# Local attention layers: 64-row transposes in pairs, fixed PSUM banks, another order of work

## The chip, the cores and the metric

The kernel runs as one program on one core of a Trainium2 chip. The metric is device time in microseconds (us). All tensors of the part that changes are fp32.

## The reference

A small language model is computed for 2 sequences of 1024 tokens with 256 channels: an embedding with two attentions, a quantised feed-forward, a mixture with a recurrence, and then six local layers. Only the local layers change. One of them is, cut to what matters:

```python
def attn_layer(x, Wqkv, qs, ksc, Wo):               # 16 heads of 64, window 64
    q, k, v = split(x @ Wqkv)
    q, k = l2norm(q) * qs, l2norm(k) * ksc
    q = q * cos * scale + rotate_half(q) * sin * scale
    k = k * cos / scale + rotate_half(k) * sin / scale
    # each window of 64 queries sees its own 64 keys and the 64 before them
    sim = einsum('bhwie,bhwje->bhwij', bq, look(bk)) * 8.0
    out = einsum('bhwij,bhwje->bhwie', softmax(where(mask, -max, sim)), look(bv))
    return out @ Wo
def ffn_layer(x, g, bln, W1, b1, W2, b2):           # 256 -> 2 x 682 -> 256
    a, gate = split(layernorm(x) * g + bln @ W1 + b1)
    return a * gelu(gate) @ W2 + b2
for i in range(6):
    x = attn_layer(shift_tokens(x), ...) + x
    x = ffn_layer(shift_tokens(x), ...) + x
```

`shift_tokens` moves the second half of the channels down by one token.

## The kernel before, in words

The local layers (`local_layers`) work on tiles of 128 tokens: 16 tiles a layer, 6 layers, 96 tiles in one unbroken sequence. Each engine has a list of jobs, its `step`, written out by hand, and runs it once for each tile, in order; a job names its lag, so in step t TensorE projects queries for tile t (`project(t0, "q", ...)`), keys and values for tile t-1, turns and scores tile t-2, weighs values for tile t-3, and does the feed-forward of tile t-5. The engines keep in step through semaphores alone. The steps of layers 1 to 4 stand in a loop.

What a tile goes through: `project` (six products of 128 x 512), `take_qk` (ScalarE, copies and squares), `sum_squares`, `cosines`, `add_sines`, `normalise` (VectorE) with `swapped` and `invert_norms` (GpSimd), `transpose_q` and `transpose_k` (TensorE, against an identity, into PSUM), `take_q` (VectorE) and `take_k` (ScalarE) back to SBUF, `scores` (TensorE, 64 x 64 tiles of the array, four side by side), `mask_scores` and `maxima` (VectorE), `exponentials` (ScalarE), `invert_sums` (VectorE), `normalise_probs` (GpSimd), `transpose_p`, `take_p` (half on VectorE, half on ScalarE), `weigh` (128 x 64 tiles, two side by side), `take_o`, `project_out`, `residual` (VectorE). Then the token shift: `shift_a` on SyncE's DMA queue moves a half tile down by one partition, and `moments(t4, 1)` on VectorE waits for it. After `standardise` and `transpose_xn` comes `ffn_in`, `gelu`, `gate`, `ffn_out` and `finish`.

A transpose of before takes 128 rows and 128 columns, four to a PSUM bank: 8 for the queries of a tile, 8 for the keys, 16 for the probabilities. PSUM: four banks go round among the wide jobs (`W_JOBS`), three among the transposes and small ones (`T_JOBS`), in the order of the list; bank 7 holds the two narrow sums. `area_free` makes TensorE wait until the bank's last job has been read.

SyncE's `step` loads the next layer's weights a piece at a time, each when the last reader of the old ones is done. Three of its jobs stand near the token shift: `load_qk(t0, 0)`, 1 MB, ahead of `shift_a` in the step in which a layer's first tile begins, waits for the last query projection of the layer before; `load_v`, 1 MB, at the end of that step, waits for the last value projection; `load_wo`, 1 MB, at the end of a step two later, waits for the last `project_out`. `load_norm`, small, waits for the last `take_xn`.

Of the kernel before, what the change touches and what calls it, by code (L numbers as in the profile page):

```python
# [12 lines left out]
P = 128  # L13
# [1943 lines left out]
def local_layers(c, spilled, ahead):  # L1957

    nc, ins = c.nc, c.ins
    with ExitStack() as ctx:  # L1960
# [61 lines left out]
        qt_done, kt_done, qt_taken, kt_taken = some("qt_done"), some("kt_done"), some("qt_taken"), some("kt_taken")  # L2022
# [3 lines left out]
        p_done, p_taken = some("p_done", 4), some("p_taken", 4)  # L2026
# [7 lines left out]
        W_JOBS = [("k", 0, 1), ("f", 2, 5), ("k", 1, 1), ("f", 0, 5), ("f", 1, 5), ("s", 0, 2), ("s", 2, 2), ("s", 1, 2), ("s", 3, 2), ("v", 1, 1), ("q", 0, 0), ("q", 1, 0), ("v", 0, 1)]  # L2034
        T_JOBS = [("x", 0, 0), ("qt", 0, 2), ("p", 0, 3), ("qt", 1, 2), ("kt", 1, 2), ("kt", 0, 2), ("p", 3, 3), ("p", 1, 3), ("p", 2, 3), ("o", 0, 3), ("o", 1, 3), ("xn", 0, 4)]
        W_BANKS, T_BANKS = 4, 3
        NARROW_JOBS = [("w2", 0, 5), ("wo", 0, 3)]
# [11 lines left out]
        def area_free(pe, jobs, kind, index, n, banks=1):  # L2049

            at = [(k, x) for k, x, _ in jobs].index((kind, index))
            t, back = n + jobs[at][2], 0
            for _ in range(8 * len(jobs)):
                at -= banks
                while at < 0:
                    at, back = at + len(jobs), back + 1
                k, x, lag = jobs[at]
# [8 lines left out]
        def bank_of(jobs, banks, first, kind, index, j):  # L2066

            at = [(k, x) for k, x, _ in jobs].index((kind, index))
            return c.PS[:, first + (len(jobs) * (j + jobs[at][2]) + at) % banks, :]

        def wide(kind, index, j):
            return bank_of(W_JOBS, W_BANKS, 0, kind, index, j)

        def turned(kind, index, j):
            return bank_of(T_JOBS, T_BANKS, W_BANKS, kind, index, j)

        def score_bank(q, j):

            return wide("s", q, j).rearrange("p (i k) -> p i k", i=4)
# [25 lines left out]
        with nc.Block() as block:  # L2105
# [162 lines left out]
            def _(pool):  # L2268
# [64 lines left out]
                def step(t, i, l):  # L2333
                    t2, t3, t4, t5, t6 = (stage(t, i, l, lag) for lag in (2, 3, 4, 5, 6))
                    if t3:
                        invert_norms(t3)
                    if t3:
                        swapped(t3, 1, 1)
                    if t3:
                        swapped(t3, 1, 0)  # L2340
                    if t2:
                        rotate_part(t2)
                    if t4:
                        normalise_probs(t4, 0)
                    if t4:
                        normalise_probs(t4, 1)
                    if t4:
                        normalise_probs(t4, 3)
                    if t4:
                        normalise_probs(t4, 2)  # L2350
                    if t5:
                        add_bias(t5)
                    if t2:
                        swapped(t2, 0, 0)
                    if t5:
                        invert_deviation(t5)
                    if t2:
                        swapped(t2, 0, 1)
                    if t6 and ends(t6):
                        add_residual(t6)  # L2360
# [3 lines left out]
            def _(pe):  # L2364
                def transpose_x(tile):
                    n, j, ly = tile
                    area_free(pe, T_JOBS, "x", 0, n, T_BANKS)
                    bank = turned("x", 0, j)
# [5 lines left out]
                def project(tile, kind, half):  # L2374
                    n, j, ly = tile
                    w = "qkv".index(kind)
                    area_free(pe, W_JOBS, kind, half, n, W_BANKS)
# [4 lines left out]
                    for k in range(DC):  # L2382
                        at = (j % 4) * P + 1 - k
                        rhs = (wqk[:, w, k, half * CH:(half + 1) * CH] if w < 2 else wv[:, k, half * CH:(half + 1) * CH])
                        mm = pe.matmul(wide(kind, half, j), xT[:, k, at:at + P], rhs, start=(k == 0), stop=(k == DC - 1))  # L2385
# [639 lines left out]
```

## Time and profile before

| | |
|---|---|
| median of 3 runs | 4024.27 us (4022.85 to 4025.42) |
| span of the profiled execution | 4021.8 us |
| TensorE (PE) busy | 3913.3 us, 97% |
| VectorE (DVE), ScalarE (ACT), GpSimd (POOL) busy | 2987.0, 2685.2, 2150.0 us |
| local layers | about 1180 to 4022 us |

The span goes from the first to the last instruction; a timed run is some 2.5 us longer than that. A busy share is an average over stages with different limits. PE's matmuls are pipelined: a row's duration covers a matmul's passage through the array, and what one costs in a row of many is the distance between starts. PEld is the weight load that goes ahead of each matmul.

### The profile page before, as it was taken

To read this page: it belongs to the slowest core of one execution; us is meant where nothing else is said; L and a number is where in the kernel's file an instruction comes from. 1 tells how busy PE (TensorE), PEld (TensorE's weight loads), DVE (VectorE), ACT (ScalarE), POOL (GpSimd) and SP (SyncE) were. 2 spreads that over 40 slices of the span, in tenths; PEclk is the share of its full clock that TensorE was granted. 3 is DMA by queue.
4 is the path that set the end of the run, shared out by engine and by line. 5 is a ranking of instruction groups with operands and counts; after the bars stand their busy time and mean duration, and the time that the engine had idled before them with its cause. 6 is when DMAs were issued, how large, how long until landed. Compare 5 with 4: busy or idle time off the path is not lost.

```text
span 4021.8 us, 95883 instructions
## 1 busy us (share of the span) xinstructions
PE 3913.3 (97%) x32396; PEld 2815.8 (70%) x32396; DVE 2987.0 (74%) x5305; ACT 2685.2 (67%) x7154; POOL 2150.0 (53%) x1351
## 2 busy tenths in 40 slices
PE   8999999999689999999999999999999999999998
PEld 4666546666346777777777777777777777777777
DVE  6888558886778777777777777777777777777775
ACT  3777537776647666677767667676766767666775
POOL 2000010000138777777777777777777777776764
PEclk8999989999799999999999999999999999999999
DMA  6111143220130001110012000120011100111110
GB/s 165 44 47 42 21 126 78 56 52 21 63 124 22 19 23 44 39 43 19 23 53 55 22 18 21 53 54 19 22 45 39 44 18 22 52 55 26 24 25 22
DMA packets 103125, 177.24 MB, mean 44 GB/s; under 512 B 27140, under 2 KB 61728, under 8 KB 102560
## 3 DMA queue, kind: packets, MB, share of 16 engines
q1 hardware_dynamic: 101920, 169.54, 15.7%
q8 instruction: 247, 4.05, 0.4%
q0 software_dynamic: 768, 2.10, 0.3%
q14 instruction: 190, 1.56, 0.1%
HBM read 94.77 MB, written 23.07 MB: 29 GB/s over the span
## 4 chain that ended last, share of the span: by engine, by line
PE 69%; POOL 0%; DVE 0%; issue 0%; ACT 0%; POOLq 0%; ACTq 0%; DVEq 0%
PE PS L2385 24%; PE PS L2489 11%; PE PS L2465 8%; PE PS L2504 7%; PE PS L2454 5%; PE PS L2426 5%; PE PS L2435 4%; PE PS L2405 2%; PE PS L2395 2%; PE PS L2493 1%; PE PS L2474 1%; PE PS L2371 1%; POOL rinv L2304 0%; DVE rot L2740 0%; POOL swp L2294 0%
## 5 line engine op out<-in xcount | busy, mean ns | idle before, releaser
L2385 PE MATMUL PS<-B,xT 128*128 128x512 f32 x2304 | 1055.2, 594 | 1.5 <-POOL hidden L2275 1.5
L2330 POOL TENSOR_TENSOR probs<-probs,prob_recip 128x512 f32<-128x512 f32 x384 | 569.1, 1484 | 394.3 <-DVE prob_recip L2769 394.3
L1014 DVE TENSOR_REDUCE maxima<-PS 128x1 f32<-128x512 f32 x1024 | 632.3, 680 | 110.9 <-PE PS L848 110.5
L2385 PEld LDWEIGHTS PS<-B,xT 128*128 128x128 f32 x2304 | 424.0, 191 | 384.0 <-issue 373.7
L978 ACT ACTIVATE probs<-PS 128x512 f32<-128x512 f32 x1024 | 520.2, 602 | 155.6 <-PE PS L862 155.0
L2294 POOL TENSOR_TENSOR swp<-raw,table 128x512 f32<-128x512 f32 x384 | 611.2, 1602 | 3.8 <-DVE ss L2711 3.7
L2640 ACT ACTIVATE probs<-probs,neg 128x128 f32<-128x128 f32 x1536 | 596.7, 401 | 7.1 <-DVE neg L2763 6.0
L2304 POOL TENSOR_TENSOR rinv<-ssm,power 128x32 f32<-128x32 f32 x96 | 524.5, 5463 | 3.1 <-DVE ssm L2718 2.3
L2489 PE MATMUL PS<-xnT,B 128*128 128x128 f32 x3840 | 475.4, 275 | 0.9 <-issue 0.9
L2489 PEld LDWEIGHTS PS<-xnT,B 128*128 128x128 f32 x3840 | 451.5, 192 | 2.2 <-issue 2.1
L848 PE MATMUL PS<-k_stack,q_stack 112*128 112x512 f32 (+1 forms) x1024 | 429.9, 441 | 8.0 <-PEq L715 5.2
L862 PE MATMUL PS<-q_stack,k_stack 128*128 128x512 f32 x1024 | 393.3, 415 | 2.1 <-ACT probs L978 2.1
L832 POOL COPY v_head<-B 128x256 f32 (+1 forms) x64 | 25.3, 404 | 685.9 <-PE PS L873 646.6
L2740 DVE TENSOR_TENSOR rot<-rot,rinv 128x1024 f32<-128x1024 f32 x192 | 334.2, 1740 | 30.1 <-POOL rinv L2304 30.1
L2465 PE MATMUL PS<-B,oT 128*128 128x256 f32 x1536 | 347.4, 379 | 0.6 <-DVE X L2836 0.6
L2465 PEld LDWEIGHTS PS<-B,oT 128*128 128x128 f32 x1536 | 291.6, 190 | 80.3 <-issue 44.5
L2754 DVE TENSOR_TENSOR probs<-PS,maskf 128x512 f32<-128x512 f32 x384 | 263.2, 686 | 110.2 <-PE PS L2454 110.0
L2748 DVE COPY qT<-PS 128x512 f32<-128x512 f32 x192 | 132.6, 691 | 275.1 <-PE PS L2395 275.0
L2631 ACT ACTIVATE oT<-PS 128x512 f32<-128x512 f32 x192 | 114.8, 598 | 298.3 <-PE PS L2454 298.3
L2588 ACT ACTIVATE raw<-PS 128x512 f32<-128x512 f32 x384 | 229.9, 599 | 124.6 <-PE PS L2385 111.8
L2640 ACT ACTIVATION_READ_ACCUMULATOR probs<-probs,neg 128x1 f32 x1536 | 307.2, 200 | 0.0
L2324 POOL TENSOR_TENSOR rstd<-vare,power 128x1 f32<-128x1 f32 x96 | 137.9, 1436 | 311.7 <-DVE vare L2808 311.7
(281 smaller groups left out, 7343.4 us busy)
## 6 DMA issues: line engine op xcount, KB each, us to landing
V_window<-V SPq DMA_DIRECT2D x180, 256.0 KB, 2.9
B<-in_L_ffn_Wqkv SPq DMA_DIRECT2D x18, 1024.0 KB, 5.6
B<-in_L_ffn_W SPq DMA_DIRECT2D x18, 640.0 KB, 4.7
q_stack<-spin_qk SPq DMA_DIRECT2D x128, 80.0 KB
k_stack<-spin_qk SPq DMA_DIRECT2D x128, 80.0 KB
tok_qk<-H SPq DMA_DIRECT2D x32, 256.0 KB
q_stack<-tok_qk SPq DMA_DIRECT2D x128, 64.0 KB, 2.7
k_stack<-tok_qk SPq DMA_DIRECT2D x128, 64.0 KB, 2.7
```

The costliest lines, as they stand in the source:

```text
L848: pe.matmul(SM(r, k), qs[0:KMAX, r, q * P:(q + 1) * P], ks[0:KMAX, r, half * CH:(half + 1) * CH], start=True, stop=True).then_inc(sm_done, 1)
L862: pe.matmul(ST(r, k), ks[:, r, (k // 2) * P:(k // 2 + 1) * P], qs[:, r, (k % 2) * CH:(k % 2 + 1) * CH], start=True, stop=True).then_inc(st ...
L978: act.activation(probs[:, k // 2, (k % 2) * CH:(k % 2 + 1) * CH], ST(r, k), ACT.Exp).then_inc(exp_done, 1)
L1014: dve.tensor_reduce(maxima[:, k // 2, k % 2:k % 2 + 1], SM(r, k), AX.X, ALU.max).then_inc(sm_maxed, 1)
L2294: pool.tensor_tensor(swp[:, w, :, a:a + LD // 2], raw[:, w, :, b:b + LD // 2], table[:, j % 2, 2 + w, a:a + LD // 2].rearrange("p (o d) -> ...
L2304: pool.tensor_tensor(rinv[:, :], ssm[:, :], power[:, :], ALU.pow).then_inc(S["inv_ready"], 1)
L2330: pool.tensor_tensor(view, view, psr[:, 4 * q:4 * q + 4].rearrange("p (h o) -> p h o", o=1) .to_broadcast([P, 4, P]), ALU.mult).then_inc(p ...
L2385: mm = pe.matmul(wide(kind, half, j), xT[:, k, at:at + P], rhs, start=(k == 0), stop=(k == DC - 1))
L2465: mm = pe.matmul(ATT, oT[:, j % 2, k * P:(k + 1) * P], wo[:, k, :], start=(k == 0), stop=(k == PAIRS - 1))
L2489: mm = pe.matmul(bank[:, at * P:(at + 1) * P], w1[:, w, k, f * P:(f + 1) * P], xnT[:, k, :], start=(k == 0), stop=(k == DC - 1), skip_grou ...
L2640: ins_ = act.activation(probs[:, h, :], src, ACT.Exp, bias=neg[:, h:h + 1], accum_out=psum_[:, h:h + 1])
L2740: dve.tensor_tensor(rot[:, w, :, :], rot[:, w, :, :], rinv[:, w * LH:(w + 1) * LH].rearrange("p (h o) -> p h o", o=1).to_broadcast([P, LH, ...
```

## The change

Queries, keys and probabilities are turned by transposes of 64 rows instead of 128: two for each block, one for rows 0 to 63 and one for rows 64 to 127, each with 64 columns of the identity, into two different PSUM banks. Queries and keys of a tile are turned in one job each, the probabilities in two jobs of 8 heads, so `transpose_q` has 16 instructions where there were 8, and so on. The copies out of PSUM are as many and as large as before but write pieces of 64. All seven shared banks are now assigned by a table (`JOBS`, last column), and every engine's `step` is reordered but SyncE's.

```diff
-        W_JOBS = [("k", 0, 1), ("f", 2, 5), ("k", 1, 1), ...
-        T_JOBS = [("x", 0, 0), ("qt", 0, 2), ("p", 0, 3), ...
-        W_BANKS, T_BANKS = 4, 3
+        JOBS = [("k", 0, 1, 5), ("k", 1, 1, 0), ("x", 0, 0, 1), ("f", 2, 5, 5), ...
...
-                def transpose_q(tile, half):
-                    n, j, ly = tile
-                    area_free(pe, T_JOBS, "qt", half, n, T_BANKS)
-                    bank = turned("qt", half, j)
+                def transpose_q(tile):
+
+                    n, j, ly = tile
+                    for v in range(2):
+                        area_free(pe, JOBS, "qt", v, n)
                     pe.wait_ge(rotated[0], n + 1)
-                    for i in range(4):
-                        pair = 4 * half + i
-                        mm = pe.transpose(bank[:, i * P:(i + 1) * P], rot[:, 0, 2 * pair:2 * pair + 2, :].rearrange("p h d -> p (h d)"), c.ident[:, :])
-                    mm.then_inc(qt_done[half], 1)
+                    pe.sem_inc(S["pe_settled"], 1)
+                    for pair in range(PAIRS):
+                        for v in range(2):
+                            rows = slice(v * WINDOW, (v + 1) * WINDOW)
+                            mm = pe.transpose(bank_of("qt", v)[:, pair * WINDOW:(pair + 1) * WINDOW],
+                                              rot[rows, 0, 2 * pair:2 * pair + 2, :].rearrange("p h d -> p (h d)"), c.ident[rows, rows])
+                    mm.then_inc(qt_done, 1)
...
+                    for i in range(8):
+                        for v in range(2):
+                            rows = slice(v * WINDOW, (v + 1) * WINDOW)
+                            mm = pe.transpose(bank_of("p", 2 * u + v)[:, i * WINDOW:(i + 1) * WINDOW], probs[rows, 8 * u + i, :], c.ident[rows, rows])
+                    mm.then_inc(p_done[u], 1)
...
-                def take_q(tile, half):
+                def take_q(tile, v):
                     n, j, ly = tile
-                    dve.wait_ge(qt_done[half], n + 1)
-                    wait(dve, s_done[half], n - 1)
-                    dve.tensor_copy(qT[:, j % 2, half * CH:(half + 1) * CH], turned("qt", half, j)).then_inc(qt_taken[half], 1)
+                    dve.wait_ge(qt_done, n + 1)
+                    for u in range(2):
+                        wait(dve, s_done[u], n - 1)
+                    dve.tensor_copy(qT[:, j % 2, :].rearrange("p (i t) -> p i t", i=PAIRS)[:, :, v * WINDOW:(v + 1) * WINDOW],
+                                    bank_of("qt", v).rearrange("p (i t) -> p i t", i=PAIRS)).then_inc(qt_taken[v], 1)
```

How the order moves, first on TensorE, one step from the x transposes (`PS<-ident,X`) to the scores (`PS<-kT,qT`). Before:

```order
L2371 MATMUL PS<-ident,X 128x128 x2
L2489 MATMUL PS<-xnT,B 128x128 x4
L2493 MATMUL PS<-xnT,w_tail 106x128 x2
L2395 MATMUL PS<-ident,rot 128x128 x4
L2385 MATMUL PS<-B,xT 128x512 x2
L2435 MATMUL PS<-ident,probs 128x128 x4
L2489 MATMUL PS<-xnT,B 128x128 x8
L2395 MATMUL PS<-ident,rot 128x128 x4
L2405 MATMUL PS<-ident,rot 128x128 x8
L2489 MATMUL PS<-xnT,B 128x128 x8
L2435 MATMUL PS<-ident,probs 128x128 x12
L2426 MATMUL PS<-kT,qT 64x128 x32
```

The same stretch of a step after, up to the first products with the values (`PS<-probs,V_window`), 15 more rows of which stand between them and the scores:

```order
L2364 MATMUL PS<-ident,X 128x128 x2
L2496 MATMUL PS<-xnT,B 128x128 x4
L2500 MATMUL PS<-xnT,w_tail 106x128 x2
L2496 MATMUL PS<-xnT,B 128x128 x8
L2442 MATMUL PS<-ident,probs 128x64 x16
L2391 MATMUL PS<-ident,rot 128x64 x16
L2496 MATMUL PS<-xnT,B 128x128 x8
L2405 MATMUL PS<-ident,rot 128x64 x16
L2442 MATMUL PS<-ident,probs 128x64 x16
L2461 MATMUL PS<-probs,V_window 64x64 x2
```

The transposes stand in two blocks now (first half of the probabilities with the queries, second half with the keys), twice as many instructions with half the columns; both key projections have moved ahead of the x transposes, and the scores behind the products with the values.

Then VectorE, from the residual (`A<-PS,X`) on. Before, the moments (`BN_STATS stats<-A`, the second of the two waits for the token shift) stand eleven rows behind it:

```order
L2784 TENSOR_TENSOR A<-PS,X 128x256
L2711 TENSOR_REDUCE ss<-swp 128x16
L2769 RECIPROCAL prob_recip<-prob_sums 128x4
L2734 TENSOR_TENSOR rot<-rot,swp 128x1024
L2748 COPY qT<-PS 128x512
L2769 RECIPROCAL prob_recip<-prob_sums 128x4
L2740 TENSOR_TENSOR rot<-rot,rinv 128x1024
L2774 COPY probs<-PS 128x512
L2769 RECIPROCAL prob_recip<-prob_sums 128x4
L2828 SCALAR_TENSOR_TENSOR hidden<-PS,b_347,hg 128x128
L2828 SCALAR_TENSOR_TENSOR hidden<-PS,b_347,hg 42x128
L2794 BN_STATS stats<-A 128x6 x2
```

And after:

```order
L2787 TENSOR_TENSOR A<-PS,X 128x256
L2740 TENSOR_TENSOR rot<-rot,rinv 128x1024
L2771 RECIPROCAL prob_recip<-prob_sums 128x4
L2797 BN_STATS stats<-A 128x6 x2
L2771 RECIPROCAL prob_recip<-prob_sums 128x4 x2
L2712 TENSOR_REDUCE ss<-swp 128x16 x2
L2831 SCALAR_TENSOR_TENSOR hidden<-PS,b_347,hg 128x128
L2831 SCALAR_TENSOR_TENSOR hidden<-PS,b_347,hg 42x128
L2805 BN_AGGR mv<-stats 128x2
L2776 COPY probs<-PS 128x8x64
L2749 COPY qT<-PS 128x8x64 x2
```

The moments have moved to three rows behind the residual, and the sums of squares (`ss<-swp`), a gate (`hidden<-PS`), the copy of the probabilities and both copies of the queries stand behind them. On TensorE the query projection now ends a step, where the value projection did, and `project_out` stands just ahead of it.

## Rows read from the trace of the kernel before

**Rows 1.** Busy time by stretch: PE, PEld, DVE, ACT, POOL; clock, DMA, GB/s.
```profile
1290.00:3927.00 2637.00, 2636.89 (x23398) 2004.61 (x23397) 1961.28 (x3420) 1838.66 (x5375) 1917.31 (x1090) 1.00 0.13 34
3927.00:4022.00 95.00, 82.24 (x773) 70.68 (x771) 50.00 (x109) 50.69 (x159) 42.70 (x34) 0.99 0.08 21
```

**Rows 2.** TensorE's timeline, one step: start us, us, line, out<-moving,weights, tile, shape, records.
```profile
2527.34 0.38 PE L2371 MATMUL PS<-ident,X 128*128 128x128 f32 x2
2527.56 1.06 PE L2489 MATMUL PS<-xnT,B 128*128 128x128 f32 x8
...
2531.04 0.60 PE L2435 MATMUL PS<-ident,probs 128*128 128x128 f32 x4
2531.48 1.95 PE L2489 MATMUL PS<-xnT,B 128*128 128x128 f32 x16
2533.27 0.60 PE L2395 MATMUL PS<-ident,rot 128*128 128x128 f32 x4
...
2536.36 1.47 PE L2435 MATMUL PS<-ident,probs 128*128 128x128 f32 x12
2537.77 1.98 PE L2426 MATMUL PS<-kT,qT 64*64 64x128 f32 x64
2539.67 0.34 PE L2454 MATMUL PS<-probs,V_window 128*64 128x64 f32 x4
2539.84 0.29 PE L2454 MATMUL PS<-probs,V 128*64 128x64 f32 x4
...
2541.47 0.29 PE L2454 MATMUL PS<-probs,V 128*64 128x64 f32 x4
2541.69 2.86 PE L2504 MATMUL PS<-B,hidden 128*128 128x256 f32 x12
2544.38 3.60 PE L2385 MATMUL PS<-B,xT 128*128 128x512 f32 x8
...
2549.75 3.62 PE L2465 MATMUL PS<-B,oT 128*128 128x256 f32 x16
2553.21 3.60 PE L2385 MATMUL PS<-B,xT 128*128 128x512 f32 x8
2556.64 0.38 PE L2371 MATMUL PS<-ident,X 128*128 128x128 f32 x2
```

**Rows 3.** Weight loads by shape, 1290 to 3900 us: count, busy us (overlaps once), mean ns.
```profile
L2435 PEld LDWEIGHTS PS<-ident,probs 128*128 128x128 f32 x1424 | 163.6, 141 | 47.7 <-issue 46.9
L2426 PEld LDWEIGHTS PS<-kT,qT 64*64 64x64 f32 x5696 | 154.5, 133 | 15.0 <-issue 15.0
L2454 PEld LDWEIGHTS PS<-probs,V 128*64 128x64 f32 x2848 | 144.6, 138 | 0.0
```

**Rows 4.** VectorE's timeline near two of a layer's weight loads.
```profile
2564.33 0.29 DVE L2794 BATCH_NORM_STATS2 stats<-A 128x6 f32<-128x128 f32 x1 [1.89 <-DMA A<-A]
2564.55 0.67 DVE L2748 COPY qT<-PS 128x512 f32<-128x512 f32 x1
2565.14 1.21 DVE L2711 TENSOR_REDUCE ss<-swp 128x16 f32<-128x1024 f32 x1
2566.26 1.12 DVE L2828 SCALAR_TENSOR_TENSOR hidden<-PS,b,hg 128x128 f32<-128x128 f32 x4
...
2621.42 0.30 DVE L2794 BATCH_NORM_STATS2 stats<-A 128x6 f32<-128x128 f32 x1 [0.34 <-DMA A<-A]
```

**Rows 5.** SyncE's issues of the two loads ahead of those shifts.
```profile
2555.33 0.38 SPq L2134 DMA_DIRECT2D B<-in_L_ffn_Wqkv  x1
2612.25 0.39 SPq L2141 DMA_DIRECT2D B<-in_L_ffn_Wo  x1
```

**Rows 6.** The tile A, which the token shift writes: its DMAs' time to landing.
```profile
DMA to landing us min/median/max: 4.2/4.2/7.8
```

**Rows 7.** TensorE's timeline in the first steps, a wait in brackets.
```profile
1202.36 0.66 PE L2395 MATMUL PS<-ident,rot 128*128 128x128 f32 x4 [2.75 <-DVE rot L2740]
```

**Rows 8.** Busy time by stretch just behind that wait, columns as in the first group.
```profile
1203.62:1207.04 3.42, 2.94 (x7) 1.23 (x5) 3.42 (x3) 1.73 (x4) 3.34 (x3) 0.50 0.08 25
```

More of the change, by code:

```diff
@@ L2047, in local_layers, with area_free @@
         LAST_LAG = 6
-        def area_free(pe, jobs, kind, index, n, banks=1):
-            at = [(k, x) for k, x, _ in jobs].index((kind, index))
-            t, back = n + jobs[at][2], 0
+        def area_free(pe, jobs, kind, index, n):
+            at = [(k, x) for k, x, _, _ in jobs].index((kind, index))
+            bank, t, back = jobs[at][3], n + jobs[at][2], 0
             for _ in range(8 * len(jobs)):
-                at -= banks
-                while at < 0:
+                at -= 1
+                if at < 0:
                     at, back = at + len(jobs), back + 1
-                k, x, lag = jobs[at]
+                k, x, lag, other = jobs[at]
+                if other != bank:
+                    continue
                 before = t - back - lag
@@ L2064, in area_free, with bank_of @@
                     return
[L2066 to L2075, printed above, removed]
+        def bank_of(kind, index):
+            return c.PS[:, [b for k, x, _, b in JOBS if (k, x) == (kind, index)][0], :]
         def score_bank(q, j):
-            return wide("s", q, j).rearrange("p (i k) -> p i k", i=4)
+            return bank_of("s", q).rearrange("p (i k) -> p i k", i=4)
         def steps(eng, step):
@@ L2399, in transpose_k @@
+                    mm.then_inc(qt_done, 1)
+                def transpose_k(tile):
                     n, j, ly = tile
-                    area_free(pe, T_JOBS, "kt", half, n, T_BANKS)
-                    bank = turned("kt", half, j)
+                    for v in range(2):
+                        area_free(pe, JOBS, "kt", v, n)
                     pe.wait_ge(rotated[1], n + 1)
-                    for i in range(4):
-                        pair = 4 * half + i
-                        mm = pe.transpose(bank[:, i * P:(i + 1) * P], rot[:, 1, 2 * pair:2 * pair + 2, :].rearrange("p h d -> p (h d)"), c.ident[:, :])
@@ L2406, in transpose_k @@
-                    mm.then_inc(kt_done[half], 1)
+                    pe.sem_inc(S["pe_settled"], 1)
+                    for pair in range(PAIRS):
+                        for v in range(2):
+                            rows = slice(v * WINDOW, (v + 1) * WINDOW)
+                            mm = pe.transpose(bank_of("kt", v)[:, pair * WINDOW:(pair + 1) * WINDOW],
+                                              rot[rows, 1, 2 * pair:2 * pair + 2, :].rearrange("p h d -> p (h d)"), c.ident[rows, rows])
@@ L2408, in scores @@
+                    mm.then_inc(kt_done, 1)
                 def scores(tile, u):
@@ L2484, in ffn_in @@
                     pe.wait_ge(S["w_1"], 64 * ly + 64)
-                    bank = wide("f", part, j)
+                    bank = bank_of("f", part)
                     for at in range(4 if part < 2 else 2):
@@ L2647, in gelu @@
                     wait(act, h_ready[part], n)
-                    bank = wide("f", (0, 2)[part], j)
+                    bank = bank_of("f", (0, 2)[part])
                     if part == 0:
@@ L2723, in cosines @@
                     dve.wait_ge(S[("raw_q", "raw_k")[w]], 2 * n + 2)
-                    for h in range(2):
-                        wait(dve, (qt_done, kt_done)[w][h], n)
+                    wait(dve, (qt_done, kt_done)[w], n)
                     dve.tensor_tensor(rot[:, w, :, :], raw[:, w, :, :],
@@ L2823, in gate @@
                     wait(dve, S["w2_done"], n - 1)
-                    bank = wide("f", part + 1, j)
+                    bank = bank_of("f", part + 1)
                     for f in (range(4) if part == 0 else (4, 5)):
```

259 lines of the change are left out of this document (127 added, 132 removed).

## The prediction

> **What bounds the kernel now.** I read the busy time by stretch first: in the steady part of the local layers TensorE is busy 2636.89 of 2637 us, while VectorE, GpSimd and ScalarE are busy 1961, 1917 and 1839 [rows 1]. TensorE waits for nobody there, so a microsecond taken from its work in a step is a microsecond of the step, as long as nobody makes it wait. Then TensorE's timeline for one step: from one pair of x transposes to the next it is 2556.64 - 2527.34 = 29.30 us [rows 2]. By 29.30 us, the other three engines have 21.8, 21.3 and 20.4 us of work in a step. Then the weight loads by shape [rows 3], and last VectorE and SyncE near a layer's loads [rows 4, 5], because the new order moves VectorE's wait for the token shift.
>
> **Transposes.** Four 128-row transposes take 2531.48 - 2531.04 = 0.44 us [rows 2], 0.109 us each; 32 a tile make 3.50 us. The change makes 32 pairs of them. No row shows an fp32 transpose of 64 rows. Bounds of a pair: not under 0.053 us, since 64 columns are half of the 128 that take 0.109; not over 0.109, the price of two halves one behind the other. The nearest row is the product with the values, also 64 moving columns in two tiles side by side, four records a row: 14 rows from 2539.84 to 2541.47, 0.116 us a row, 0.058 us a pair [rows 2]. That the halves of the rows can run and load together is shown by the scores, four 64 x 64 tiles of which two differ in the rows alone: 5696 loads of 133 ns are 757 us, yet cover 154.5, so almost five are under way at once [rows 3]. A load's length goes with what is loaded, not with the rows: 128 x 64 and 64 x 64 load in 138 and 133 ns; the transposes' 128 columns load in 141, not longer [rows 3]. So I take 0.058: 32 pairs are 1.86 us and save 1.64.
>
> One rule speaks against it. In the scores the next four loads begin while the products before them in the same tiles still run, else 16 rounds of load and product could not fit 1.90 us [rows 2, 3]. The Trainium skill, "TensorE: Matmul & The Clock Gate", Part 3, "The mechanism", says that a weight load overlaps running matmuls only when the row group differs. By it each half's load would stand behind its own product, a pair would cost about a whole transpose again, and the 1.64 us would be nothing; the scores' rows disagree, and I go by them.
>
> **Switches of tile shape.** Now there are three in a step. Ahead of the scores: 12 transposes take 1.41 us to the next row instead of 1.31, 0.10 over. Scores: 1.90 us against 16 x 0.109 = 1.75, 0.15 over. Values: 2.02 against 16 x 0.116 = 1.86, 0.16 over. The output product behind them: 2.69 against 12 x 0.216 (16 take 2553.21 - 2549.75 = 3.46), 0.10 over [rows 2]. Together 0.51, 0.17 a switch. After, the order has six: into the first block of transposes, back for a piece of the feed-forward, into the second block, then values, scores and back. Three more cost 0.51. Bounds: nothing, if the 64-row transposes and the products that follow hide it; 0.25 each.
>
> So a step is 29.30 - 1.64 + 0.51 = 28.17 us. In 96 tiles that is 108.5 us. 89 tiles lie in the saturated part (1424 loads at 16 a tile [rows 3]); in the tail TensorE is busy 82 of 95 us [rows 1], so of the other seven I count half: 104.5 us saved.
>
> **What costs nothing.** The copies out of PSUM are as many and as large; writing pieces of 64 is hidden as the other engines have 6 us and more to spare in 28.17. ScalarE's and GpSimd's new orders I lay beside TensorE's step with their durations and find every bank free in time, the tightest (second product with the values, key copies before the scores) by only some tenths. If that cover goes, the wait is paid in every step, 96 times.
>
> **Where VectorE's order costs.** Lay a new step out from its first key projection: two key projections 3.43, x 0.22, feed-forward pieces 1.34 and 1.79, probabilities and queries 0.47 each, feed-forward 1.79, three switches: the key transposes want to start at 10.0 us. One of their banks still holds the second half of the queries, so they wait for `take_q(t2, 1)`, and that now stands behind `moments(t4, 1)`, which waits for the token shift. Behind the shift VectorE must do the moment 0.22, two sums of squares 2 x 1.12, a gate 0.56, two copies 2 x 0.59 [rows 4] and three small ones, 4.5 us in all: the shift may come at 5.5 at the latest.
>
> In an ordinary step `project_out` ends at 28.17 - 1.72 = 26.45, `residual` at 27.1; the shift lands 4.2 us after issue [rows 6], at 31.4, which is 3.2 in the next step. VectorE idles some 3 us, TensorE does not wait. Once a layer it is otherwise:
>
> - `load_qk(t0, 0)` holds SyncE until the last query projection is done, now the end of the step (before, that was `load_v`'s place). From such a load's issue to the moments it took 2564.33 - 2555.33 = 9.0 us [rows 4, 5]; the queue was busy with 1 MB. Issued at 0.4: moments at 9.4, key transposes at 13.9, 3.9 us late. Queued behind are the rest of the probabilities, values and scores, so all of it is TensorE's loss.
> - `load_wo` is issued at 26.85; 2621.42 - 2612.25 = 9.2 us later [rows 4, 5] is 7.85 of the next step; 2.35 us late.
> - `load_norm` waits for `take_xn`, which ScalarE now does behind three groups of exponentials, at about 0.8 of the next step; the shift behind it is issued at 1.5: 0.2 us late.
>
> Before, the same arrivals cost VectorE 1.89 and 0.34 us [rows 4] and TensorE none, as the sums and copies stood ahead. Five layers begin this way: 5 x 6.45 = 32 us. And behind a wait of 2.75 us TensorE's clock stood at 0.50 for 3.42 us [rows 7, 8], 1.2 instead of 2.4 GHz, so some 1.7 us were lost; for the 3.9 us waits 5 x 1.7 = 8.5. Together 41 us. Bounds: nothing, if the wait has cover that I miss; 60, if each of the three waits takes the clock along.
>
> **Sum.** 4021.8 - 104.5 + 41 = 3958.3 us of span; the median of the runs is 2.5 above the span of the profile: 3961.
>
> **Rivals.**
> - *The halves do not run together.* A pair costs 0.109, nothing is saved and the switches and waits stay: 4024.3 + 0.51 x 96 + 41 = 4114. The place is the two transposing blocks, and it decides from a pair of 0.079 us on, where 96 x 32 x 0.030 = 94 us no longer cover 49 + 41. For it: no such row exists. Against it: the scores' loads. The rule of the Trainium skill quoted above (the same page and section) describes this case. 0.08.
> - *The shift finds cover.* The waits once a layer do not reach TensorE, for instance as the loads land sooner: 4024.3 - 104.5 = 3920. For it: loads elsewhere in the step leave the queue free. Against it: VectorE runs strictly in its order. 0.17.
> - *Another engine becomes the bound of every step*: VectorE's wait of 3 us leaves it 28.17 - 21.8 - 3 = 3.4 us, and any slip at the tight banks is paid 96 times. At 0.5 us a step: 3961 + 48 = 4009. For it: the tenths. Against it: rows 1's busy shares. 0.16.
> - My forecast has 0.56, unforeseen 0.03.
>
> **How the numbers follow.** Anything under 0.2%, 8 us, a measurement of this kernel cannot tell from no change. The range takes in the second and third rival with some microseconds around them, for switches between 0 and 0.25 us: 3908 to 4012; the first, and the unforeseen, are out. The forecast's own range is 3930 to 3985. Faster: 0.56 + 0.17 + 0.16 less 0.02 for its upper end; same 0.03; slower 0.10.
>
> **What would show it.** In the profile after: a step of about 28.2 us; 16 transposes of 64 columns in 0.45 to 0.5 us; TensorE idle ahead of the key transposes five times by about 4 and five times by about 2 us, put down to VectorE's query copy, and VectorE's moments waiting for the DMA of `A` in every step. It is wrong if 16 transposes take 0.9 us, if TensorE shows small waits in every step, or none at all at the layers' starts.

## The result, and the profile after

The changed kernel is slower: 4198.41 us median of 4 runs (4193.2 to 4202.97) against 4023.82 us (4022.85 to 4025.42) for the kernel before, ratio 1.0432 with a 95% interval of 1.0418 to 1.0447. The forecast was 3961 us.

Busy time by stretch, the profile of after, columns as in [rows 1]: the steady part of the local layers and their tail.

```profile
1290.00:4106.00 2816.00, 2638.21 (x26610) 1966.20 (x26606) 2098.49 (x3463) 1859.38 (x5419) 1758.58 (x1104) 0.98 0.13 32
4106.00:4201.00 95.00, 70.27 (x748) 60.54 (x748) 40.89 (x94) 38.20 (x118) 28.18 (x25) 0.91 0.07 17
```

TensorE, which waited for nobody in [rows 1], now idles 178 of 2816 us. Whom it waits for in that stretch says the table of its waits (out and line of the instruction that waits, what released it, us in total, times, the longest):

```profile
PE PS L2428 <- DVE hidden L2831: 85.4, 80, 1.4
PE PS L2405 <- DVE qT L2749: 54.8, 24, 4.2
PE PS L2496 <- ACT swp L2588: 35.0, 11, 3.4
```

Three waits, three stories: the scores (L2428) wait in nearly every step for the gate (`hidden`), the key transposes (L2405) wait for the query copy, the feed-forward (L2496) waits for ScalarE's `take_qk` (L2588) in the last steps. Only the second was in the forecast. TensorE's timeline for an ordinary step, as in [rows 2], shows the first:

```profile
2551.14 0.38 PE L2364 MATMUL PS<-ident,X 128*128 128x128 f32 x2
...
2554.57 0.71 PE L2442 MATMUL PS<-ident,probs 64*128 64x64 f32 x16
2555.12 0.67 PE L2391 MATMUL PS<-ident,rot 64*128 64x64 f32 x16
2555.72 2.05 PE L2496 MATMUL PS<-xnT,B 128*128 128x128 f32 x16
...
2560.87 1.10 PE L2428 MATMUL PS<-kT,qT 64*64 64x128 f32 x32
2563.24 1.10 PE L2428 MATMUL PS<-kT,qT 64*64 64x128 f32 x32 [1.26 <-DVE hidden L2831]
...
2580.89 0.38 PE L2364 MATMUL PS<-ident,X 128*128 128x128 f32 x2
```

The transposes do what they should: 16 pairs take 2555.72 - 2554.57 = 1.15 us. But the step takes 2580.89 - 2551.14 = 29.75 us, with 1.26 us of idle time in the middle of the scores. Their second half writes bank 6, which `JOBS` also gives to the feed-forward piece `f` 1; `gate(t5, 0)` reads that piece. The gate ends at 2561.98 + 1.11 = 2563.09 and the second half starts at 2563.24, 0.15 us later. So the question is why the gate is late. VectorE's timeline at that place:

```profile
2558.96 0.69 DVE L2776 COPY probs<-PS 128x512 f32<-128x512 f32 x1 [1.50 <-PE PS L2442]
2559.57 1.14 DVE L2719 TENSOR_SCALAR ssm<-ss 128x32 f32<-128x32 f32 x1
2560.63 1.42 DVE L2818 TENSOR_SCALAR xs<-A,mv,rstd 128x256 f32<-128x256 f32 x1
2561.98 1.11 DVE L2831 SCALAR_TENSOR_TENSOR hidden<-PS,b,hg 128x128 f32<-128x128 f32 x4
```

and GpSimd's at the same time:

```profile
2558.15 5.03 POOL L2287 TENSOR_TENSOR swp<-raw,table 128x512 f32<-128x512 f32 x4
```

GpSimd's four products (`swapped`) take 5.03 / 4 = 1.26 us each, so they end near 2559.4, 2560.7, 2561.9 and 2563.2. `floor_squares` begins inside the second and ends with it, `standardise` begins inside the third and ends with it. Their work is 0.12 and 0.40 us elsewhere; here they last until the running product is over.

### The profile page after: what moved, and what is told of

It reads as the page before. It is cut to its first block, busy times and chain, and to the rows that moved or that the text cites. A ratio compares the mean times of both kernels' runs of the same rounds, so it can differ in the third digit from the quotient of the medians.

```text
span 4201.2 us, 102057 instructions
## 1 busy us (share of the span) xinstructions
PE 3890.3 (93%) x35468; PEld 2755.6 (66%) x35468; DVE 3104.2 (74%) x5305; ACT 2682.7 (64%) x7130; POOL 1954.0 (47%) x1351
## 4 chain that ended last, share of the span: by engine, by line
PE 49%; DVE 9%; issue 5%; DMA 4%; POOL 3%; ACT 1%; DVEq 0%; SPq 0%; POOLq 0%; ACTq 0%
PE PS L2378 19%; PE PS L2496 8%; PE PS L2472 7%; PE PS L2511 5%; DMA A<-A 4%; PE PS L2428 3%; DVE xs L2818 2%; PE PS L2442 2%; DVE hidden L2831 2%; PE PS L2461 2%; PE PS L2405 2%; POOL rinv L2297 2%; POOL swp L2287 1%; PE PS L2391 1%; PE PS L2481 1%
## 5 line engine op out<-in xcount | busy, mean ns | idle before, releaser
L2378 PE MATMUL PS<-B,xT 128*128 128x512 f32 x2304 | 1028.3, 596 | 9.4 <-ACT V L2598 5.6
L2323 POOL TENSOR_TENSOR probs<-probs,prob_recip 128x512 f32<-128x512 f32 x384 | 472.9, 1232 | 814.2 <-DVE prob_recip L2771 814.2
L2378 PEld LDWEIGHTS PS<-B,xT 128*128 128x128 f32 x2304 | 440.4, 191 | 485.4 <-issue 465.4
L2297 POOL TENSOR_TENSOR rinv<-ssm,power 128x32 f32<-128x32 f32 x96 | 589.9, 6144 | 0.9 <-DVE ssm L2719 0.9
L2496 PE MATMUL PS<-xnT,B 128*128 128x128 f32 x3840 | 501.9, 284 | 37.4 <-ACT swp L2588 35.0
L2287 POOL TENSOR_TENSOR swp<-raw,table 128x512 f32<-128x512 f32 x384 | 508.4, 1356 | 10.7 <-DVE ss L2712 9.6
L2496 PEld LDWEIGHTS PS<-xnT,B 128*128 128x128 f32 x3840 | 466.7, 197 | 48.0 <-ACT swp L2588 38.2
L2797 DVE BATCH_NORM_STATS2 stats<-A 128x6 f32<-128x128 f32 x192 | 53.6, 279 | 444.7 <-DMA A<-A 444.6
L2734 DVE TENSOR_TENSOR rot<-rot,swp 128x1024 f32<-128x1024 f32 x192 | 312.9, 1630 | 7.3 <-issue 4.0
L2740 DVE TENSOR_TENSOR rot<-rot,rinv 128x1024 f32<-128x1024 f32 x192 | 242.0, 1260 | 90.3 <-POOL rinv L2297 90.2
L2428 PE MATMUL PS<-kT,qT 64*64 64x128 f32 x6144 | 214.5, 277 | 90.2 <-DVE hidden L2831 86.2
L2511 PE MATMUL PS<-B,hidden 128*128 128x256 f32 x1152 | 267.4, 382 | 1.6 <-issue 1.6
```

What stands on the lines that cost most here:

```text
L2287: pool.tensor_tensor(swp[:, w, :, a:a + LD // 2], raw[:, w, :, b:b + LD // 2], table[:, j % 2, 2 + w, a:a + LD // 2].rearrange("p (o d) -> ...
L2297: pool.tensor_tensor(rinv[:, :], ssm[:, :], power[:, :], ALU.pow).then_inc(S["inv_ready"], 1)
L2323: pool.tensor_tensor(view, view, psr[:, 4 * q:4 * q + 4].rearrange("p (h o) -> p h o", o=1) .to_broadcast([P, 4, P]), ALU.mult).then_inc(p ...
L2378: mm = pe.matmul(bank_of(kind, half), xT[:, k, at:at + P], rhs, start=(k == 0), stop=(k == DC - 1))
L2496: mm = pe.matmul(bank[:, at * P:(at + 1) * P], w1[:, w, k, f * P:(f + 1) * P], xnT[:, k, :], start=(k == 0), stop=(k == DC - 1), skip_grou ...
L2511: mm = pe.matmul(FFN, hidden[:, j % 2, f, :], w2[:, f, :], start=(f == 0), stop=(f == W2C - 1), skip_group_check=True)
```

## The experiments

Where the time of a kernel went is given below by steps: the distances between TensorE's x transposes (L2364), summed over the first six steps (head), the 65 ordinary steps, the 15 at the layers' starts (three in each of five layers), the last nine, and what lies behind them (tail).

**1. The last layer.** In its steps GpSimd adds the residual, `add_residual(t6)`. Its timeline of after, in one of them:

```profile
3857.11 2.51 POOL L2287 TENSOR_TENSOR swp<-raw,table 128x512 f32<-128x512 f32 x2
3866.78 1.57 POOL L2311 TENSOR_TENSOR H_back<-H_back,X 128x256 f32<-128x256 f32 x1 [7.17 <-DVE X L2839]
3868.31 3.48 POOL L2287 TENSOR_TENSOR swp<-raw,table 128x512 f32<-128x512 f32 x2
3871.75 5.44 POOL L2297 TENSOR_TENSOR rinv<-ssm,power 128x32 f32<-128x32 f32 x1
```

GpSimd stands 7.17 us for the sum that VectorE's `finish` writes; the key products and the norms come behind. From 3830 to 4060 us ScalarE's `take_qk` waits 24.4 us, in six waits, for VectorE's `add_sines`, which takes those products in, and the feed-forward needs the bank that `take_qk` reads.

```diff
-        LAST_LAG = 6
+        LAST_LAG = 7
...
-                    if t6 and ends(t6):
-                        store_tile(t6)
+                    if t7 and ends(t7):
+                        store_tile(t7)
...
-                    if t6 and ends(t6):
-                        add_residual(t6)
+                    if t7 and ends(t7):
+                        add_residual(t7)
```

> The changed kernel with the last layer's add_residual (GpSimd) and store_tile (SyncE) one step later, nothing else. Theory: in the last layer GpSimd stops in every step at add_residual, which needs the sum that VectorE writes only some 5 us later, and the key products and norms behind it come late. Then the nine steps of 35.3 to 37.3 us fall to the 29.7 of the others, 9 x 5.8 = 52 us, and the tail, 26 us longer than before the change, loses part of that: 4198 becomes 4120 to 4146 us. Rival: the last layer's steps are long for another reason (the output transfers on SyncE's queue, or no loads to pace it): the time stays above 4190 us.

Measured: 4118.03 us, ratio to before 1.0238 (1.0221 to 1.0255), 80 us under the changed kernel and 2 us under the range expected. The last nine steps fall from 35.8 to 29.2 us on average, the tail from 143 to 123. GpSimd in the same place of the last layer:

```profile
3852.46 2.51 POOL L2287 TENSOR_TENSOR swp<-raw,table 128x512 f32<-128x512 f32 x2
3854.93 0.78 POOL L2311 TENSOR_TENSOR H_back<-H_back,X 128x256 f32<-128x256 f32 x1
3855.67 3.47 POOL L2287 TENSOR_TENSOR swp<-raw,table 128x512 f32<-128x512 f32 x2
```

The wait is gone. The run moved two jobs, so one more moves the store alone.

```diff
-                    if t6 and ends(t6):
-                        store_tile(t6)
+                    if t7 and ends(t7):
+                        store_tile(t7)
```

> The changed kernel with store_tile alone (SyncE) a step later in the last layer; add_residual stays where it is. It tells apart what the run with both moved together. Theory: GpSimd's wait in add_residual is what lengthens the last layer's steps; the transfers hold nobody. Then the last nine steps stay at 35 to 37 us and the time within 10 us of 4198. Rival: the wait of SyncE for the stored tile, with the token shift queued behind it, is the cause: then the time falls to 4120 to 4150 us as with both.

Measured: 4199.16 us, ratio 1.0434 (1.0417 to 1.0451): nothing. The last nine steps stay at 35.4 to 37.5 us, so it is the residual's wait.

**2. Who is late at the scores.** Three kernels ask it in different ways: the small operation moved out of the products' way, the gate moved ahead of it, and the small operation left in its place but done by another kind of instruction.

```diff
+                    if t1:
+                        floor_squares(t1)
                     if t4:
                         variance(t4)
                     if t3:
                         take_p(t3, 1, 0)
-                    if t1:
-                        floor_squares(t1)
```

> The changed kernel with VectorE's floor_squares moved some places up, ahead of variance, into a time in which GpSimd waits. Theory: floor_squares takes 1.15 instead of 0.12 us, and standardise up to 1.42 instead of 0.40, only because GpSimd's products (swapped) run beside them; the gate behind them is late by that, and with it the bank of the scores. Then floor_squares takes 0.12 us again, standardise still meets the products, and TensorE's wait ahead of the scores falls from 1.25 us to 0.1 to 0.5: steps of 28.6 to 29.0, the time 4198 - 70 x 0.95 = about 4130 us. Rival: the operations are slow for themselves (a wait that the row swallows): floor_squares still takes 1.15 us in its new place, and the time stays within 10 us of 4198.

```diff
+                    if t5:
+                        gate(t5, 0)
                     if t1:
                         floor_squares(t1)
                     if t4:
                         standardise(t4)
-                    if t5:
-                        gate(t5, 0)
```

> The changed kernel with VectorE's gate(t5, 0) moved up, ahead of floor_squares and standardise; those still run beside GpSimd's products. Theory: the gate alone frees the bank on which the second half of the scores waits. Then floor_squares and standardise stay as slow as they are (1.1 and up to 1.4 us), but the gate ends 1 to 2.5 us sooner, TensorE's wait ahead of the scores is gone and an ordinary step takes 28.45 us: 70 x 1.25 = 88 us less, 4110 us; up to 20 us more than that if the normalised tile then comes late for its transposes. Rival: the queue of VectorE behind the gate (cosines, masks) is the true bound; then the wait moves to the next reader and the time stays above 4180 us.

```diff
-                    dve.tensor_scalar(ssm[:, :], ss[:, :], 1e-24, None, ALU.max).then_inc(S["ss_floor"], 1)
+                    dve.tensor_reduce(ssm[:, :], ss[:, :, :], AX.X, ALU.max).then_inc(S["ss_floor"], 1)
```

(`ss` has a second column here that holds 1e-24.)

> The changed kernel with floor_squares in its place, but as a reduction (maximum of the sum and a constant beside it) instead of an operation with a scalar. Theory: the operation with a scalar waits for GpSimd's product that runs beside it, a reduction does not. Then the row takes 0.12 to 0.25 us instead of 1.15, in the same place and beside the same products; standardise, still an operation with a scalar, takes the wait in most steps (up to 1.4 us), and the time is that of floor_squares moved alone, 4100 to 4130 us. Rival: any operation of VectorE on those 32 sums waits there: the row stays at 1.1 us and the time within 10 us of 4198.

Measured: 4114.39 us, ratio 1.0223 (1.0206 to 1.024), ordinary steps 28.62 us, with `floor_squares` moved (16 us under its expectation); 4121.59 us, 1.024 (1.0222 to 1.0257), 28.66 us, with the gate moved; 4106.36 us, 1.021 (1.0193 to 1.0227), 28.52 us, as a reduction. Each takes most of the wait away, and with it 77 to 92 us. By the median over the steps, the scores take 3.36 us to the next row after the change; with the gate moved they take 1.91, as in [rows 2], and a projection (L2378) now waits up to 0.3 us for a mask copy; with the other two 0.2 to 0.3 us is left (2.22 and 2.13). The two operations, grouped by line over 2000 to 4000 us (count, busy us, mean ns); before the change:

```profile
L2718 DVE TENSOR_SCALAR ssm<-ss 128x32 f32<-128x32 f32 x67 | 8.5, 127 | 0.0
L2815 DVE TENSOR_SCALAR xs<-A,mv,rstd 128x256 f32<-128x256 f32 x69 | 28.1, 407 | 0.7 <-issue 0.7
```

after:

```profile
L2719 DVE TENSOR_SCALAR ssm<-ss 128x32 f32<-128x32 f32 x64 | 61.9, 967 | 0.0
L2818 DVE TENSOR_SCALAR xs<-A,mv,rstd 128x256 f32<-128x256 f32 x64 | 86.2, 1346 | 0.0
```

with `floor_squares` moved:

```profile
L2719 DVE TENSOR_SCALAR ssm<-ss 128x32 f32<-128x32 f32 x66 | 10.6, 160 | 0.0
L2818 DVE TENSOR_SCALAR xs<-A,mv,rstd 128x256 f32<-128x256 f32 x66 | 78.6, 1191 | 0.0
```

as a reduction, in the place of after:

```profile
L2721 DVE TENSOR_REDUCE ssm<-ss 128x32 f32<-128x64 f32 x66 | 13.8, 209 | 0.0
L2820 DVE TENSOR_SCALAR xs<-A,mv,rstd 128x256 f32<-128x256 f32 x66 | 64.0, 970 | 0.0
```

The same 32 maxima, in the same place beside the same products, take 0.97 us as an operation with a scalar and 0.21 us as a reduction, and the operation with a scalar takes 0.16 us elsewhere. It is not VectorE's order as such, nor the work: it is that kind of operation beside GpSimd's products.

**3. The layers' starts.** TensorE's waits at one layer's start, after; the key transposes of three steps:

```profile
2591.50 1.12 PE L2405 MATMUL PS<-ident,rot 64*128 64x64 f32 x16 [3.98 <-DVE qT L2749]
...
2684.93 0.71 PE L2405 MATMUL PS<-ident,rot 64*128 64x64 f32 x16 [2.93 <-DVE qT L2749]
...
2716.06 0.71 PE L2405 MATMUL PS<-ident,rot 64*128 64x64 f32 x16 [1.33 <-DVE qT L2749]
```

VectorE in the first of them, to be read beside [rows 4]:

```profile
2586.69 0.29 DVE L2797 BATCH_NORM_STATS2 stats<-A 128x6 f32<-128x128 f32 x1 [8.64 <-DMA A<-A]
...
2587.24 2.35 DVE L2712 TENSOR_REDUCE ss<-swp 128x16 f32<-128x1024 f32 x2
...
2590.68 1.27 DVE L2749 COPY qT<-PS 128x512 f32<-128x512 f32 x2
```

and SyncE's issues ahead of it, as in [rows 5], the load of the query weights and the token shift:

```profile
2577.88 0.39 SPq L2119 DMA_DIRECT2D B<-in_L_ffn_Wqkv  x1
2578.53 0.69 SPq L2199 DMA_DIRECT2D A<-A  x1
```

From the load's issue to the moments it is 2586.69 - 2577.88 = 8.8 us (9.0 were taken from [rows 4, 5]), and the key transposes start 2591.50 - 2586.98 = 4.5 us after the moments have ended. This is the chain as predicted. In the run that tests it the moments stand behind the first query copy.

```diff
-                    if t4:
-                        moments(t4, 0)
-                    if t4:
-                        moments(t4, 1)
-                    if t4:
-                        moments_ready(t4)
...
                     if t2:
                         take_q(t2, 1)
+                    if t4:
+                        moments(t4, 0)
+                    if t4:
+                        moments(t4, 1)
+                    if t4:
+                        moments_ready(t4)
                     if t2:
                         take_q(t2, 0)
+                    if t4:
+                        aggregate(t4)
```

> The changed kernel with both moments moved down, behind take_q(t2, 1), and aggregate ahead of variance. Theory: the waits ahead of the key transposes at a layer's start (4.0, 2.8 and 1.3 us, five times) come from VectorE standing at the moments until the token shift lands, with the query copy behind it. Then these waits are gone, 5 x 8.1 = 41 us; those steps then have the ordinary wait of 1.25 us at the scores, which gives some 13 us back: 4198 becomes about 4170 us. Rival: the query copy is late by itself: the time stays within 8 us of 4198.

Measured: 4083.39 us, ratio 1.0147 (1.013 to 1.0164): 115 us less, not 28. The mechanism holds: the steps at the layers' starts take 29.2 instead of 32.7 us, and no key transpose waits from the sixth step on. The size missed, because the ordinary steps fell too, from 29.69 to 29.09 us, and the last nine from 35.8 to 33.9. VectorE's timeline in an ordinary step of this run:

```profile
2542.08 0.88 DVE L2719 TENSOR_SCALAR ssm<-ss 128x32 f32<-128x32 f32 x1
2542.88 1.42 DVE L2818 TENSOR_SCALAR xs<-A,mv,rstd 128x256 f32<-128x256 f32 x1
2544.22 1.11 DVE L2831 SCALAR_TENSOR_TENSOR hidden<-PS,b,hg 128x128 f32<-128x128 f32 x4
```

and GpSimd's:

```profile
2541.63 6.01 POOL L2287 TENSOR_TENSOR swp<-raw,table 128x512 f32<-128x512 f32 x4
```

With the moments, `variance` came later, so GpSimd's products begin 0.45 us ahead of `floor_squares` instead of 1.42 us, and it meets the first of them instead of the second: 0.88 instead of 1.14 us here, 0.45 instead of 0.97 in the mean over 2000 to 4000 us. Over the 65 ordinary steps `floor_squares` begins at the same place of a step in both kernels and takes 0.45 instead of 1.10 us, `standardise` 1.43 instead of 1.36, and the gate ends 0.58 us sooner: that is the 0.60 us of a step. No run changes this alone, and what the last nine gained was not traced.

**4. The three together**: `add_residual` and `store_tile` a step later, `floor_squares` ahead of `variance`, the moments behind `take_q(t2, 1)`; and the same with the gate moved in place of `floor_squares`.

> The changed kernel with three moves at once: add_residual and store_tile a step later in the last layer, floor_squares ahead of variance, moments behind take_q(t2, 1). Theory: these three are all that stands between the changed kernel and TensorE's own work. TensorE's own work in a step was 29.7 - 1.25 = 28.45 us, so every step from the sixth tile on, at the layers' starts and in the last layer too, takes 28.45 to 28.6 us; 89 x 0.85 = 76 us less than the kernel before, some 20 us of it given back at the head, where TensorE waits in steps 1 to 4: 3960 to 3985 us. Rival: a fourth wait appears where the three go; then over 4000 us.

> As the kernel with three moves, but with gate(t5, 0) ahead of floor_squares and standardise in place of moving floor_squares. Theory: the gate is early, but floor_squares and standardise then stand ahead of the masks of the scores and, beside GpSimd's products, cost some 1.5 us there; TensorE waited 0.25 us for the mask copy of a score bank in most steps when the gate was moved alone. So 10 to 20 us more than with floor_squares moved: 3970 to 4000 us. Rival: with the moments out of the way that wait is gone too, and both versions take the same within 5 us.

Measured: 3950.38 us, ratio 0.9815 (0.9798 to 0.9831), and 3989.64 us, ratio 0.9915 (0.9898 to 0.9931). The first beats the kernel before by 75 us and is the best version found; it came out 10 us under its expectation, since a step takes 28.25 us and not 28.45. The second lies in its range but 39 us above the first, where 10 to 20 were expected: the wait becomes one for the masks in most steps, 0.2 us as idle time, and ordinary steps take 28.78 us. TensorE with the three moves, busy time from 1290 us to the tail and one step:

```profile
1290.00:3854.00 2564.00, 2560.27 (x26434) 1912.19 (x26433) 1983.30 (x3439) 1845.20 (x5378) 1731.26 (x1095) 1.00 0.14 35
```

```profile
2416.18 0.38 PE L2364 MATMUL PS<-ident,X 128*128 128x128 f32 x2
...
2417.73 1.95 PE L2496 MATMUL PS<-xnT,B 128*128 128x128 f32 x16
2419.61 0.71 PE L2442 MATMUL PS<-ident,probs 64*128 64x64 f32 x16
...
2420.76 2.05 PE L2496 MATMUL PS<-xnT,B 128*128 128x128 f32 x16
...
2444.47 0.38 PE L2364 MATMUL PS<-ident,X 128*128 128x128 f32 x2
```

TensorE is busy as in [rows 1] again, and the step takes 2444.47 - 2416.18 = 28.29 us (most take 28.25). Against it the changed kernel loses, by steps:

| | after | three moves | lost |
|---|---|---|---|
| head, first 6 steps | 136.1 us | 131.1 us | 5 |
| 65 ordinary steps | 29.69 each | 28.31 each | 90 |
| 15 steps at the layers' starts | 32.74 each | 28.62 each | 62 |
| last 9 steps | 35.82 each | 28.30 each | 68 |
| tail | 142.9 | 114.5 | 28 |

Together 253 us, of the spans' 4201.2 - 3948.9 = 252.3.

**5. What the transposes are worth.** Both runs are the kernel with three moves. In the first the transposes are of 128 rows again:

```diff
                     for i in range(8):
-                        for v in range(2):
-                            rows = slice(v * WINDOW, (v + 1) * WINDOW)
-                            mm = pe.transpose(bank_of("p", 2 * u + v)[:, i * WINDOW:(i + 1) * WINDOW], probs[rows, 8 * u + i, :], c.ident[rows, rows])
+                        mm = pe.transpose(bank_of("p", 2 * u + i // 4)[:, i % 4 * P:(i % 4 + 1) * P], probs[:, 8 * u + i, :], c.ident[:, :])
```

(the same for queries and keys, and the copies out of PSUM to match). In the second the halves of a job come one behind the other:

```diff
-                    for i in range(8):
-                        for v in range(2):
+                    for v in range(2):
+                        for i in range(8):
```

> The kernel with three moves, its transposes undone: 32 of 128 rows as before the change, same order and same banks. Theory: a pair of 64-row transposes costs 0.06 us where a 128-row one costs 0.109, and three switches of tile shape go: TensorE's work in a step is that of the kernel before, 29.30 us, and the time is that of the three moves + 89 x 0.85 = 76 us. Rival: the transposes save nothing and the shorter step comes from the new order: the time is that of the three moves within 10 us.

> The kernel with three moves (3950 us, 28.25 us a step), its 64-row transposes in another order: in each job first all eight of rows 0 to 63, then all eight of rows 64 to 127, instead of in turns. Theory: a pair costs 0.062 us because the two halves run side by side; one behind the other each costs what a 64-column product costs alone, 0.05 to 0.07 us, so the 64 of a step take 3.2 to 4.5 us instead of 2.3: steps of 29.2 to 30.4 us, 4030 to 4140 us. Rival: the array takes short transposes at that rate in any order (the engine looks ahead far enough, or side by side plays no part): the time stays within 10 us of 3950.

Measured: 4058.48 us, ratio 1.0084 (1.0067 to 1.0101), and 4049.06 us, ratio 1.0065 (1.0048 to 1.0082). TensorE at the first block of transposes, and at the scores, with 128 rows:

```profile
2462.94 1.95 PE L2490 MATMUL PS<-xnT,B 128*128 128x128 f32 x16
2464.73 1.04 PE L2436 MATMUL PS<-ident,probs 128*128 128x128 f32 x8
2465.60 1.04 PE L2389 MATMUL PS<-ident,rot 128*128 128x128 f32 x8
2466.48 1.95 PE L2490 MATMUL PS<-xnT,B 128*128 128x128 f32 x16
...
2472.12 2.24 PE L2424 MATMUL PS<-kT,qT 64*64 64x128 f32 x64
2474.29 0.44 PE L2475 MATMUL PS<-ident,xs 128*128 128x128 f32 x2
```

with the halves one behind the other:

```profile
2486.50 0.83 PE L2442 MATMUL PS<-ident,probs 64*128 64x64 f32 x13
...
2488.07 2.05 PE L2496 MATMUL PS<-xnT,B 128*128 128x128 f32 x16
```

and the weight loads of the latter, 1290 to 3800 us, as in [rows 3]:

```profile
L2442 PEld LDWEIGHTS PS<-ident,probs 64*128 64x128 f32 x2720 | 149.5, 138 | 10.2
```

The block takes 1.75 us with 128 rows (16 x 0.109), 1.57 with halves in turn and 1.15 with halves side by side. One by one, the first transposes in turn, all in rows 0 to 63, start at 2486.62, 2486.68, 2486.74 and 2486.80, 0.062 us apart; side by side the pairs, too, start 0.062 us apart, two for the time of one.

These runs lie 4058 - 3950 = 108 and 99 us above the three moves, but not all of that is the transposes'. The scores take 2474.29 - 2472.12 = 2.17 us to the next row with 128 rows, and 2495.79 - 2493.62 = 2.17 in turn, against 2427.85 - 2425.94 = 1.91 with the three moves. The gate's wait is back: with 128 rows `standardise`, now later in the step, takes 1.25 us beside `swapped` where it takes 0.54 with the three moves, the gate ends at 2473.10, and the thirty-third of the 64 scores starts at 2473.25, 0.15 us behind it as in the changed kernel. The table of waits does not show it, since the records of the scores ahead cover the pause. So of 29.50 - 28.25 = 1.25 us a step the transposes with their switches are 1.00 and the wait 0.25, and in turn, of 29.33 - 28.25 = 1.08, they are 0.82 and 0.26. The pairs are worth 1.00 us a step, 89 us over 89 steps by this estimate, and 0.82 of it comes from running side by side. The first run took 30 us more than its expectation: 0.25 x 89 = 22 us are this wait; without it a step with 128-row transposes takes 29.25 us, near the 29.30 of before.

## Why the prediction was wrong

**The step that failed** is the one under "What costs nothing": "find every bank free in time". ScalarE's and GpSimd's new orders were laid beside TensorE's step, and VectorE's, in the next part, only down to the query copies. Neither `floor_squares` nor `standardise`, nor the gate behind them on which a bank of the scores hangs, is in the working, and what GpSimd does to their durations is not either. In the kernel before they take 0.12 and 0.40 us, and the first falls into a pause of GpSimd. After, both run beside `swapped` and take 1.14 and 1.42 us in the step shown, 2.04 us more; with the three moves, where they take 0.13 and 0.54, the gate ends some 0.5 us before the scores would wait for it. The wait is paid in every step, as the prediction said of a lost cover; that was its third rival, with 0.16 and 0.5 us a step. It was 1.25 us as idle time and 1.4 us a step (29.69 against 28.31), and the runs of experiment 2 show the cause. The same layout stopped short of the last layer: `add_residual` exists there alone, its place in the list did not change, and the prediction does not name it. Ahead of the change GpSimd waited there too, 66.7 us in 16 waits, with cover: TensorE's last nine steps took 29.3 us each. After, it waited 118.4 us in 16, and the key products behind it had none. That and the store moved together are 80 us; the store alone is nothing.

**The transposes** came out as forecast. A block of 16 pairs was to take 16 x 0.058 + 0.17 for leaving the shape = 1.10 us and took 1.15. Entering it costs 0.09 us more (the feed-forward ahead takes 2419.61 - 2417.73 = 1.88 us with the three moves, 2464.73 - 2462.94 = 1.79 with 128 rows). A step without waits takes 28.25 us where 28.17 were forecast: 1.05 us saved instead of 1.13. The rival in which the halves do not run together is refuted by the block of 1.15 us. The sentence of the Trainium skill that the prediction takes up ("TensorE: Matmul & The Clock Gate", Part 3, "The mechanism"), by which a load overlaps running products only where the row group differs, does not fit the records either. With the halves in turn, neighbours in one row group follow each other 0.062 us apart while a load of theirs takes 0.138 us, and a load begins at 2486.62 while the product that started just ahead of it in the same rows is recorded until 2486.84; the ends of products in the records are modelled. The same section also lets a load go ahead into a background weight buffer, which no run here shows or excludes.

**The layers' starts** came about by the chain that was forecast, but cost more: the key transposes waited 3.98, 2.93 and 1.33 us against 3.9, 2.35 and 0.2. The third was mis-sized: the moments waited 6.21 us for the shift there. So was the clock's share: behind the wait of 3.98 us the profile after shows it at 0.50, 1.2 of 2.4 GHz, for 3.5 us (columns as in [rows 8]):

```profile
2591.50:2595.00 3.50, 3.50 (x62) 3.38 (x64) 2.00 (x4) 1.68 (x3) 2.91 (x3) 0.50 0.00 0
```

Behind the wait of 2.93 us it fell as well, to 0.58 in the mean from 2684.93 to 2689.00 us; the forecast counted it for the first wait of a layer alone and had the others in its upper bound. Over a step without waits, 28.25 us, the fifteen steps cost 67 us: 41 by the late key transposes, 10 by waits left at the scores, and the other 16, by this estimate, by the clock, which stood at 0.50 for 41 us of these steps. The forecast had 32 and 8.5 for the first and the last, so its 41 us were 57, below its bound of 60. The rival in which the shift finds cover is refuted as the kernel stands. With the moments moved it does, and the price of that rival, 3920 us, is missed by 30 us: 13 lie in the head (131.1 us against 117.9 for the first six steps of before; 128.7 to 136.1 in the versions of the new order), which the prediction left out, 17 in steps of 28.31, 28.62 and 28.30 instead of 28.17 (65 x 0.14 + 15 x 0.45 + 9 x 0.13). What makes the head longer was not tried; TensorE's idle time from 1180 to 1300 us is 18.9 us against 8.3, about half of it ahead of projections that need ScalarE's value copy (5.5 us in two waits) and of key transposes that need the query copy (4.3 in three).

So the whole is: the forecast's 3961 less its 41 us for the starts is 3920, and 13 us in the head and 17 in the steps make the 3950 of the three moves. The 248 us from there to 4198 go with the three waits, of which the forecast held 41.

## What to carry to other kernels

A layout of engines on paper needs, for each short operation, what the neighbour on the shared path does at that moment: a duration read from the old order holds only in the old order. Where a table assigns buffers with margins of tenths, put the job that frees a buffer ahead of work that nobody waits for, or, which was worth 39 us more here, take the short operations out of the neighbour's way; and look at the stretches with jobs of their own (a last layer, a layer's start) apart from the steady step. Such a margin holds only for the lengths at which it was read: the gate's wait came back when the transposes alone grew. A slower kernel may hold a good change: here 75 us of gain lay under 248 us of waits, and three moves brought it out.

## What the runs showed of the hardware

An operation of VectorE with a scalar, SBUF to SBUF, that began while GpSimd ran one of `swapped`'s products of two SBUF operands lasted until that product ended: 0.12 us of work took 1.14, 0.40 took 1.42. The trace shows that as a long row, not as a wait, so no table of waits names GpSimd. The Trainium skill, "SBUF — State Buffer", "Who interferes with whom", has it that such an operation can take a pair of ports that it shares with GpSimd, that the one issued first keeps it for the whole instruction, and that a reduction takes no part in that; the traces agree, with 0.21 us for the reduction. It is not the scalar form alone: in the kernel before, VectorE's `normalise`, a product of two SBUF operands, took 2.30 us when it began inside a product of `swapped` (at 2549.47 us) and 1.19 when it began first (at 2530.22); there GpSimd's product that began 0.16 us later took 1.93 us where the next took 1.04. Gates and masks, which read one operand from PSUM, kept their 0.34 and 0.68 us beside `swapped` after the change. Nor does every instruction of GpSimd do this: in the kernel before, `standardise` took its 0.40 us while `invert_norms` (5.44 us) was running.

Two transposes of 64 rows in different row halves of the array cost 0.072 us side by side (1.15 / 16, with the way out of the shape), 0.098 us in turn (1.57 / 16), and one of 128 rows 0.109 us. In turn they are cheaper than 2 x 0.062 since the records show the second half's first ones starting among the first half's last.
